# GpSimd joins the second norm's statistics, the last state is multiplied unsplit, and the first MAX8s give two signals

## The edit

It has three parts. In the slots, and for tile T - 3, the second norm's bn_aggr leaves VectorE: GpSimd reads the raw statistics of bn_stats (count, mean and spread of the even and of the odd elements) and joins them itself, in four small operations ahead of the power and the product that it did before. The two last tiles keep bn_aggr. In the tail the last quarter's state is no longer split into a high and a low part: TensorE multiplies the state as float32 with half of the joined weights (half_w), which GpSimd prepares, and the bias row goes ahead of the wait for the state. In the first round, the MAX8s signal after head 11 and after head 15 instead of only after head 15; the first MATCH_REPLACE8s wait for the first signal, and those of heads 12 to 15 for the second. (FIRST_HEADS is 12, BEFORE_STATS is 4.)

```diff
+            def joined_deviation(t):
+
+                pool.wait_ge(ln2_stat, t + 1)
+                nc.gpsimd.tensor_tensor(apart2[:, 0:1], st2[:, 1:2], st2[:, 4:5], ALU.subtract).then_inc(ln2_apart, 1)
+                nc.gpsimd.tensor_tensor(both2[:], st2[:, 1:3], st2[:, 4:6], ALU.add).then_inc(ln2_joined, 1)
+                pool.wait_ge(ln2_apart, 2 * t + 1)
+                nc.gpsimd.tensor_scalar(apart2[:, 1:2], apart2[:, 0:1], apart2[:, 0:1], 0.25, ALU.mult, ALU.mult
+                                        ).then_inc(ln2_apart, 1)
+                pool.wait_ge(ln2_joined, t + 1)
+                pool.wait_ge(ln2_apart, 2 * t + 2)
+                nc.gpsimd.tensor_scalar(ve2[:], both2[:, 1:2], 1.0 / D, apart2[:, 1:2], ALU.mult, ALU.add
+                                        ).then_inc(ln2_var_in, 1)
+                pool.wait_ge(ln2_var_in, t + 1)
+                nc.gpsimd.tensor_scalar(ve2[:], ve2[:], EPS, None, ALU.add).then_inc(ln2_eps, 1)
+                pool.wait_ge(ln2_eps, t + 1)
+                at_least(pool, yhat_in, t)
+                nc.gpsimd.tensor_tensor(rs2[:], ve2[:], minus_half[:], ALU.pow).then_inc(rs2_in, 1)
+                pool.wait_ge(rs2_in, t + 1)
+                nc.gpsimd.tensor_scalar(nm2[:], both2[:, 0:1], rs2[:], -0.5, ALU.mult, ALU.mult).then_inc(rstd2, 1)
...
@@ GpSimd, in slot(i, u) @@
                 if there(t - 2):
-                    inverse_deviation(t - 2, mv2, ve2, rs2, nm2, ln2_var, ln2_eps, rs2_in, rstd2, yhat_in)
+                    joined_deviation(t - 2)
...
@@ GpSimd, at its end @@
             deviation(T - 1)
+            pool.wait_ge(kept_in, T)
+            nc.gpsimd.tensor_tensor(half_w, wfh[:, 7].bitcast(F32), wfl[:, 7].bitcast(F32), ALU.add).then_inc(half_w_in, 1)
+            pool.wait_ge(half_w_in, 1)
+            nc.gpsimd.tensor_scalar(half_w, half_w, 0.5, None, ALU.mult).then_inc(half_w_in, 1)
...
@@ VectorE, in slot(i, u) @@
-                    largest(top1, u, range(H)).then_inc(top1_in, 1)
+                    largest(top1, u, range(FIRST_HEADS)).then_inc(top1_in, 1)
+                    largest(top1, u, range(FIRST_HEADS, H)).then_inc(top1_in, 1)
...
-                    hold(dve, held, top1_in, t + 1)
+                    dve.wait_ge(top1_in, 2 * t + 1)
                     take_out(neg, top1, u, range(BEFORE_STATS))
...
                     take_out(neg, top1, u, range(BEFORE_STATS, BEFORE_STATS + 3))
-                if there(t - 2):
-                    hold(dve, held, ln2_stat, t - 1)
-                    nc.vector.bn_aggr(mv2[:], st2[:]).then_inc(ln2_var, 1)
                 if there(t):
-                    take_out(neg, top1, u, range(BEFORE_STATS + 3, H)).then_inc(left_in, 1)
+                    take_out(neg, top1, u, range(BEFORE_STATS + 3, FIRST_HEADS))
+                    dve.wait_ge(top1_in, 2 * t + 2)
+                    take_out(neg, top1, u, range(FIRST_HEADS, H)).then_inc(left_in, 1)
...
@@ VectorE, in the tail @@
                 finish(2, 0)
-                state_low(3)
                 finish(2, 1)
...
@@ ScalarE, in the tail @@
             tanhs(2, (1,))
-            last_high(3)
             tanhs(2, (2, 3))
...
@@ TensorE @@
+            def out_last_state(dst):
+
+                pe.wait_ge(last_state_in, 2)
+                pe.wait_ge(half_w_in, 2)
+                c = (IB - 1) * 2 * P
+                for uu in range(2):
+                    last = products(dst[:, uu * D:(uu + 1) * D],
+                                    [(state[:, kk, c + uu * P:c + (uu + 1) * P], half_w[:, kk, :]) for kk in range(KD)],
+                                    start=False, skip_group_check=True)
+                return last
...
-            out_state(3).then_inc(u_ps, 1)
-            out_state(3, pt_ps[0]).then_inc(last_u_ps, 1)
+            pe.wait_ge(gate_done, 4 * (IT - 2) + 2)
+            bias_row(state_bank(3))
+            out_last_state(state_bank(3)).then_inc(u_ps, 1)
+            out_last_state(pt_ps[0]).then_inc(last_u_ps, 1)
```

More of the change, by code:

```diff
@@ L171, in build @@
         nm1, nm2 = sb("nm1", [P, T]), sb("nm2", [P, 1])
+        both2, apart2 = sb("both2", [P, 2]), sb("apart2", [P, 2])
         warm = sb("warm", [P, 4 * P], BF16)
@@ L218, in build @@
         bo_high, bo_mid = spare[:, 0, 2 * D:5 * D // 2].bitcast(BF16), spare[:, 0, 5 * D // 2:3 * D].bitcast(BF16)
+        half_w = spare[:, 1, 0:KD * D].rearrange("p (k d) -> p k d", k=KD)
         s_ps = ps("s_ps", [P, 3, 512])
@@ L264, in build @@
         last_gate_ps, last_gate_done, out_in_ps = sem("last_gate_ps"), sem("last_gate_done"), sem("out_in_ps")
-        last_u_ps = sem("last_u_ps")
+        last_u_ps, half_w_in = sem("last_u_ps"), sem("half_w_in")
+        last_var = sem("last_var")
+        ln2_joined, ln2_apart, ln2_var_in = sem("ln2_joined"), sem("ln2_apart"), sem("ln2_var_in")
         last_old_part, last_input_part, last_state_in = (
@@ L358, in inverse_deviation @@
             def inverse_deviation(t, mv, ve, rs, nm, var_in, eps_in, rs_in, rstd, applied):
-                hold(pool, held, var_in, t + 1)
+                pool.wait_ge(var_in, t + 3 - T)
                 nc.gpsimd.tensor_scalar(ve[:], mv[:, 1:2], EPS, None, ALU.add).then_inc(eps_in, 1)
@@ L577, in deviation @@
             def deviation(t):
-                inverse_deviation(t, mv2, ve2, rs2, nm2, ln2_var, ln2_eps, rs2_in, rstd2, yhat_in)
+                inverse_deviation(t, mv2, ve2, rs2, nm2, last_var, ln2_eps, rs2_in, rstd2, yhat_in)
             pipeline(pool, slot, FIRST, IT - 1, BEGIN, END)
@@ L585, in _ @@
             residual(T - 3)
-            deviation(T - 3)
+            joined_deviation(T - 3)
             bias_rows()
@@ L683, in slot @@
                         done = largest(top1, 0, range(h0, h1))
-                    done.then_inc(top1_in, 1)
+                    done.then_inc(top1_in, 2)
                     set_up_values(0)
@@ L800, in _ @@
             dve.wait_ge(ln2_stat, T - 1)
-            nc.vector.bn_aggr(mv2[:], st2[:]).then_inc(ln2_var, 1)
+            nc.vector.bn_aggr(mv2[:], st2[:]).then_inc(last_var, 1)
             add_state(0, 0)
```

## The program it belongs to

```python
def _L0_xattn_ref(q, k, v, mask, topk, ...):      # B=4, N=1024, 256 wide, 16 heads of 16, 77 keys
    scores = einsum('bhqd,bhkd->bhqk', qh, kh) / sqrt(16)
    vals, idx = top_k(scores, 64)                 # 64 of the 77 keys of each head are kept
    probs = softmax(scores with the other 13 at the lowest number)
    return einsum('bhqk,bhkd->bhqd', probs, vh) @ wo_w.T + wo_b

def step(c, xt):                                  # scanned over the 4 batches
    ft = sigmoid(xt @ wf.T + c @ uf.T + bf)
    it = sigmoid(xt @ wi.T + c @ ui.T + bi)
    gt = tanh(xt @ wc.T + c @ uc.T + bc)
    return ft * c + it * gt

h = tanh(x @ wo.T + c_final @ uo.T + bo)          # for each batch
x = x + tanh(g_xattn) * _L0_xattn_ref(_layernorm(x), ctx, ctx, ...)
x = x + tanh(g_ffn) * _L0_ffn_ref(_layernorm(x), ...)
```

## The kernel as it stood

| | |
|---|---|
| time, median of 3 runs | 481.29 us (480.56 to 482.29) |
| the profiled execution: time, span | 480.9 us, 479.2 us |
| busy: VectorE (DVE) | 457.7 us, 96% of the span |
| busy: TensorE matmul (PE), weight load (PEld) | 452.1 us (94%), 390.1 us (81%) |
| busy: ScalarE (ACT), GpSimd (POOL) | 331.3 us (69%), 325.6 us (68%) |
| chain that ended last, by engine | DVE 79%, PE 7%, POOL 5%, issue 3%, ACT 2% |
| MAX8, 1024 of them | 150.1 us busy, 224 ns each |
| MATCH_REPLACE8 on neg and on kept, 512 each | 107.9 and 107.2 us busy |
| second norm: bn_stats (L701), bn_aggr (L706), 30 each | 12.5 us (418 ns), 5.2 us (172 ns) |
| mean granted TensorE clock | 0.984 of full speed |

### Profiler output for the unedited kernel

How to read it: one execution, slowest core, us unless ns; L and a number is a source line. 1 busy time by engine, 2 the same in 40 slices (tenths; PEclk the granted TensorE clock), 3 DMA queues, 4 the chain that set the end, 5 groups by cost and what they waited for, 6 DMA issues and landing times.

```text
span 479.2 us, 12235 instructions
## 1 busy us (share of the span) xinstructions
PE 452.1 (94%) x3314; PEld 390.1 (81%) x3317; DVE 457.7 (96%) x3346; ACT 331.3 (69%) x751; POOL 325.6 (68%) x441
## 2 busy tenths in 40 slices
PE   8987769999999999999999999999999999989993
PEld 4545548898888898988988888889898888879992
DVE  4899999999999999999999999999999999996696
ACT  4578538787768778677877786886767676655653
POOL 5996746778676858586776778685867666768200
PEclk9979988999999999999999999999999999999999
DMA  8920000000000000000000000000000000000135
GB/s 280 312 88 0 2 1 2 2 1 2 1 3 1 2 1 3 1 2 2 3 1 2 1 1 2 2 1 1 3 2 1 1 2 2 1 1 2 47 111 197
DMA packets 12884, 13.07 MB, mean 27 GB/s; under 512 B 1168, under 2 KB 12688, under 8 KB 12816
## 3 DMA queue, kind: packets, MB, share of 16 engines
q1 hardware_dynamic: 12384, 12.25, 8.0%
q10 hardware_dynamic: 432, 0.05, 0.1%
HBM read 8.10 MB, written 4.19 MB: 26 GB/s over the span
## 4 chain that ended last, share of the span: by engine, by line
DVE 79%; PE 7%; POOL 5%; issue 3%; ACT 2%; DMA 1%; SPq 0%; DVEq 0%; POOLq 0%; ACTq 0%
DVE top L669 25%; DVE neg L675 20%; DVE kept L675 19%; DVE negmin L714 8%; DVE st L701 2%; PE g_ps L1329 2%; PE c_ps L1405 1%; DVE hpre L754 1%; PE s_ps L1329 1%; DVE xres L761 1%; DVE rden L726 1%; DMA xres<-x_dram 1%; POOL kbd L390 1%; POOL xres L437 1%; PE pt_ps L1291 1%
## 5 line engine op out<-in xcount | busy, mean ns | idle before, releaser
L669 DVE MAX8 top<-neg 128x8 f32<-128x77 f32 x1024 | 150.1, 224 | 0.0
L675 DVE MATCH_REPLACE8 neg<-top,neg 128x77 f32<-128x77 f32 x512 | 107.9, 223 | 0.0
L675 DVE MATCH_REPLACE8 kept<-top,neg 128x77 f32<-128x77 f32 x512 | 107.2, 225 | 0.1
L448 POOL TENSOR_TENSOR neg<-neg,negmin 128x1232 f32<-128x1232 f32 x31 | 69.7, 2250 | 33.1 <-DVE negmin L714 33.0
L1405 PE MATMUL c_ps<-vbd,probT 128*128 128x51 f32 (+2 forms) x640 | 75.1, 274 | 0.0
L1405 PEld LDWEIGHTS c_ps<-vbd,probT 128*128 128x128 f32 (+1 forms) x640 | 73.9, 192 | 0.4
L941 ACT ACTIVATE probT<-pt_ps,escale 128x512 f32<-128x512 f32 x64 | 44.0, 695 | 28.4 <-PE pt_ps L1291 28.4
L1443 PE MATMUL s_ps<-kbd,qT 64*128 64x154 f32 (+2 forms) x320 | 55.9, 403 | 0.0
L1291 PE MATMUL pt_ps<-ident,kept 128*128 128x128 f32 x320 | 47.3, 278 | 6.6 <-ACT kept L1012 3.7
L443 POOL TENSOR_TENSOR xres<-xres,attn 128x256 f32<-128x256 f32 x31 | 22.9, 737 | 43.5 <-ACT attn L1004 42.4
L1443 PEld LDWEIGHTS s_ps<-kbd,qT 64*128 64x128 f32 (+1 forms) x320 | 34.0, 194 | 19.9 <-issue 14.9
(11 more groups left out here) (250 smaller groups left out, 1186.9 us busy)
## 6 DMA issues: line engine op xcount, KB each, us to landing
xres<-x_dram SPq DMA_DIRECT2D x16, 256.0 KB, 4.6
out_dram<-xres SPq DMA_DIRECT2D x16, 256.0 KB, 2.2
hpre<-w_ffn_dram SPq DMA_DIRECT2D x1, 2048.0 KB, 11.8
hpre<-w_attn_dram SPq DMA_DIRECT2D x2, 256.0 KB, 4.3
brow<-brows_dram SPq DMA_DIRECT2D x1, 384.0 KB, 5.4
hpre<-ctxT_dram SPq DMA_DIRECT2D x1, 308.0 KB, 3.6
wa<-w_attn_dram SPq DMA_DIRECT2D x1, 256.0 KB, 4.7
wa<-w_attn_dram SPq DMA_DIRECT2D x8, 32.0 KB, 5.6
```

Of the source, the lines that this page charges most:

```text
L448: nc.gpsimd.tensor_tensor(neg[:, v], neg[:, v], negmin[:, v].rearrange("p (h o) -> p h o", o=1) .broadcast_to([P, H, NK]), ALU.add).then_i ...
L669: done = nc.vector.max(top[:, h], neg[:, u, h])
L675: done = nc.vector.match_replace(dst[:, u, h], top[:, h], neg[:, u, h], -BIG)
```

## Expected

The prediction took VectorE to bound the steady stretch at about 13.15 us a tile, with TensorE close behind. It summed 481.3 - 4.0 (slots) - 0.8 (tail) = 476.5 us, range 474.6 to 479.2.

## Timing with the edit

About level: a run takes 0.48% less time than it did.

The changed kernel takes 479.06 us (median of 7 runs, 477.65 to 479.73) against 481.29 us before (480.56 to 482.29). The ratio is 0.9952 with a 95% interval of 0.994 to 0.9965, a gain of 2.2 us. Less than half of the forecast 4.8 us came.

What follows compares the result with a forecast made beforehand.

Steps and rivals of the forecast that it cites:

- VectorE saves 0.19 us a tile: VectorE's steady tiles: the signal at head 11 removes 0.12 us, the aggregation's move the rest; 0.37 us for two tiles.
- TensorE's only wait for VectorE: Steady tiles: TensorE waits only for the magnitudes of kept, 0.24 us for two tiles; counted gain 0.27 x 15 = 4.0 us.
- The tail gives 0.8 us: Tail: with the last state unsplit and TensorE's 0.94 us idle gone, the state arrives about 0.8 us earlier than 470.67.
- GpSimd's four operations cost about 1.1 us a tile: GpSimd per tile: about 1.1 us more; idle time absorbs it in odd tiles, neg and ctxn come 0.5 us later in even ones.
- The way to slower: Even tiles: GpSimd's delay reaches TensorE in full in each pair, 15 x 0.5 = 7.5 us, giving 484 us; slower had chance 0.05.

## Review

### Why the prediction was wrong: direction right, size twice too large

The forecast was 476.5 us, a gain of 4.8 us; measured were 479.06 us, a gain of 2.2. The main cause: TensorE ran a loop of its own, through ScalarE and back, only a little faster than VectorE. Before the change it took 13.06 us a tile where no result of VectorE held it up (tiles 8 to 16), and VectorE took 13.15. After the change it took 13.09. So a VectorE that is faster by 0.2 us a tile moves the kernel by what lies between the two, 0.06 to 0.09 us a tile, and no more. With TensorE made lighter by 1.2 us for two tiles in both kernels, the same change gained 6.4 us; with ScalarE's magnitudes put ahead of its attn copy, which opens the loop, the changed kernel took 475.86 us.

Point by point.

- *VectorE saves 0.19 us a tile, 0.12 from the signals and 0.07 from the aggregation.* Right. With the lighter TensorE, where VectorE sets the pace, tiles went from 13.15 to 12.94 us, 0.21 us. The 0.12 us arise because an instruction that waits for its own engine's last result waits for the end of it, while an independent one follows after 0.14 of its 0.22 us. The Trainium skill (Perfetto Trace Analysis, DVE / Act Engine Instruction) has the same picture: the reported end is the acknowledgement of the write, the semaphore update is visible only after that, and the next instruction may begin its prefetch earlier. The trace agrees: the gap of 0.12 us is gone once the signal comes from head 11.
- *TensorE's only wait for VectorE is that for the magnitudes of kept (the scores after VectorE's second round), 0.24 us for two tiles, so it can follow by about 0.27 us for two tiles, 15 times, 4.0 us.* This is the step that failed. The wait was real, but it was followed back one step only, to ScalarE. ScalarE's magnitudes stood behind its copy of attn (the projected attention), and that waited 0.55 us for TensorE's own projection; kept itself had been finished by VectorE at 241.44 us, 0.3 us before ScalarE's attn copy began and 0.7 us before the magnitudes. A wait inside TensorE's own loop is part of its pace, and no saving on VectorE shortens it: it stayed at 1.7 us in 7 waits. So the 0.27 us for two tiles was the wrong size too: TensorE's own 26.12 us for two tiles lay 0.17 us under VectorE's 26.29, and in the changed kernel its own 26.18 lay 0.11 under them. TensorE did wait for VectorE's results, but for ctxn (the attention's context, divided by GpSimd with VectorE's reciprocals) and not for kept: 0.16 us for two tiles from tile 20 to 28, which the list of waits does not show, and 1.62 us for ctxn of tile 29. In the slots the profiled pair shows a gain of 1.3 us instead of 4.0.
- *The tail gives 0.8 us.* About right: with the unsplit last state alone the kernel took 480.0 us, a ratio of 0.9987 (0.9978 to 0.9996), 0.6 us.
- *GpSimd's four operations cost about 1.1 us a tile, and bring neg and ctxn 0.5 us late in even tiles.* They cost about that. In every second tile ctxn was then ready only about 0.5 us before TensorE took it, where it was 1.5 with the aggregation on VectorE, but TensorE did not wait for it: 0.14 us remain when it does. What they cost in the slots is 0.03 us a tile of TensorE's pace (13.09 us against 13.06), by a way that no run shows. At the end GpSimd's queue holds ctxn for 1.22 us; with the aggregation back on VectorE that wait is 0.63 us, and the kernel took 478.29 us, not told apart from 479.06.
- *The way to slower: this delay reaches TensorE in each pair, 484 us.* It did not: 0.06 us for two tiles is what TensorE lost, not 0.5.

What each part brought follows. The two signals alone gave 2.3 us (ratio 0.9953, 0.994 to 0.9967) and bring VectorE down to TensorE's pace by themselves. The aggregation's move, behind them, then adds nothing that could be measured; by the pace of TensorE it rather costs a little. The unsplit product lies in the tail and gives 0.6 us by itself. The sum of these two, 2.9 us, lies at the edge of the interval of the whole change (0.994 of 481.3 is 2.9 us).

What stays open: 0.87 us of the profiled gain are TensorE's earlier position at tile 4, and no run shows that the change caused it. With the unsplit last state alone the slots are those of the kernel before, and TensorE's mark of tile 4 came at 96.49 us, earlier than the 96.89 of the whole change and the 97.76 before it. In that kernel the lead was nearly gone by tile 28 (412.15 against 412.38), as VectorE set the pace; where TensorE sets the pace, a lead stays. The mean granted clock from 68 to 76 us was 0.61 of full speed in the profiled execution before, and 0.79 in those of the other two.

The Trainium skill (Perfetto Trace Analysis, Optimization Strategy) says to find the gaps on the engine in question and to determine which semaphore each waits for and what will update it. Done once this leads to ScalarE; done again, for ScalarE's attn copy, it leads back to TensorE, and the runs show that this second step decided.

### What to carry to other kernels

Where a second engine is nearly as full as the bottleneck, measure its own period first: take one instruction that marks each tile and divide its advance over many tiles, in a stretch where no result of the bottleneck holds the engine up. Here the mean over all tiles, 13.109 us, mixed TensorE's own 13.06 with VectorE's 13.15. If a wait of that engine leads, through another in-order queue, back to its own earlier work, it belongs to its period and is no reserve. A saving on the bottleneck beyond the difference of the two periods is then worth nothing until that loop is opened, and opening it can be free: swapping two instructions on ScalarE brought about 3 us more (475.86 against 479.06).

### What the runs showed of the hardware

- An idle column of zero does not prove that an engine is running freely. TensorE before the change is one case: its ctxn of tile 22 started 0.39 us after the products ahead of it and that of tile 8 0.23 us after, and neither shows idle time. VectorE is another. After the change VectorE's reported waits for ctxs from 200 to 400 us sum to 0.7 us, yet its tiles take 13.10 us instead of the 12.94 us that they take with the lighter TensorE. The MAX8 ahead of rden lasts 0.23 us and its successor could start after 0.14, so the first 0.09 us of such a wait are hidden under an instruction that still counts as busy. One such place in the timeline of DVE after: 0.38 us from start to start, of which 0.15 are reported.

```profile
249.38 0.23 DVE L699 MAX8 top<-neg 128x8 f32<-128x77 f32 x1
249.76 0.25 DVE L756 RECIPROCAL rden<-ctxs 128x16 f32<-128x16 f32 x1 [0.15 <-ACT ctxs L1001]
```

- TensorE's granted clock fell after its idle time of 3.6 to 3.8 us near 64 to 68 us, in both kernels, to 0.50 of full speed (1.2 GHz) for a part of the next 8 us: in the execution before from 68 to 74 us, in the one after only from 70 to 72 us, with 0.68 in the 2 us ahead of that. The windows of TensorE from 68 to 76 us (length, busy and instructions, granted clock, DMA share, GB/s), before and then after:

```profile
68.00:76.00 8.00, 8.00 (x36) 0.61 0.00 1
```

```profile
68.00:76.00 8.00, 7.56 (x44) 0.79 0.00 1
```
